# Last stage of a graph network on one core: TensorE's value products of a head in three runs instead of six

## The edit

In the step of a head's first tile (i = 0), TensorE's products with quads 6 and 7 of an earlier head, until now two runs with a turn and scores between, become one run after the turn of quad 3. In the step of the second tile (i = 1), the products of the head before, until now in the runs (0, 1), (2), (3), (4, 5), become (0, 1, 2) after the turn of quad 3, and (3, 4, 5) ahead of the turns of quad 7 and of the next tile's quad 0. No product stands any longer at the end of the step. The other engines' streams are as before, and so is every wait's meaning.

```diff
+                natural = i == 0 and tile(jj, HT * (h - 2))
                 scores(0)
                 turns(2, (3,))
-                if i == 1:
-                    products(1, (0, 1))
-                turns(2, (4,))
                 if i == 0:
-                    products(2, (6,))
-                turns(2, (5,))
+                    products(2, (6, 7))
+                else:
+                    products(1, range(3))
+                turns(2, (4, 5))
                 scores(1)
-                if i == 0:
-                    products(2, (7,))
-                if i == 1:
-                    products(1, (2,))
                 turns(2, (6,))
                 scores(2)
                 if i == 1:
-                    products(1, (3,))
+                    products(1, range(3, 6))
                 turns(2, (7,))
                 turns(1, (0,))
                 scores(3)
                 turns(1, (2,))
-                if i == 0 and tile(jj, HT * (h - 2)):
+                if natural:
                     head_natural(jj, h - 2)
                 turns(1, (1,))
-                if i == 1:
-                    products(1, (4, 5))
```

## The computation

```python
attn = jnp.einsum('nhc,mhc->hnm', q, k) / np.float32(np.sqrt(C))     # HEADS=4, C=32
mask = adj == 0.0
neg = jnp.where(mask[None], -jnp.inf, attn)
m = jnp.max(neg, axis=-1, keepdims=True)
...
e = jnp.where(mask[None], 0.0, jnp.exp(neg - jnp.where(all_inf, 0.0, m)))
denom = jnp.sum(e, axis=-1, keepdims=True)
alpha = e / jnp.where(denom == 0.0, 1.0, denom)
out = jnp.einsum('hnm,mhc->hnc', alpha, v)
```

## Baseline

| | |
|---|---|
| time, median of 3 runs | 2127.29 us (2124.14 to 2127.32) |
| the profiled execution, its time | 2123.39 us |
| its span | 2121.6 us |
| TensorE matmul (PE) busy | 2062.3 us, 97% |
| VectorE (DVE) busy | 1756.0 us, 83% |
| ScalarE (ACT) busy | 1343.5 us, 63% |
| 1400 to 1500 us, within the last stage: PE, DVE, ACT busy | 99.83, 86.15, 85.66 us |
| granted TensorE clock there | 1.00 |
| all turns of the last stage (L792) | 4,096 matmuls, 588.6 us |
| all value products (L809) | 4,096 matmuls, 300.2 us |

### Profiler output for the unedited kernel

The page is one execution under the profiler, slowest core; times in us unless marked ns, Lnnn a source line. Parts: engine busy times, 40 slices in busy tenths (PEclk is TensorE's granted clock), DMA queues, the critical chain, the costliest instruction groups (busy, mean ns, idle before and its releaser), DMA issues.

```text
span 2121.6 us, 36635 instructions
## 1 busy us (share of the span) xinstructions
PE 2062.3 (97%) x14080; PEld 1463.5 (69%) x14080; DVE 1756.0 (83%) x3583; ACT 1343.5 (63%) x1651; POOL 699.6 (33%) x384
## 2 busy tenths in 40 slices
PE   8999899979999999999899999999999999999997
PEld 3444588858888888887566666666666666666664
DVE  5998889967888888886788888888888888888885
ACT  0000277844444554552588888888888888888886
POOL 1333233220000000003544454544545446454421
PEclk9999999999999999999999999999999999999999
DMA  9888899957776777765522232222322223222200
GB/s 364 314 301 294 290 337 350 366 199 258 279 263 248 274 265 253 264 203 174 191 78 63 88 95 61 85 59 92 95 61 84 59 93 95 61 80 63 94 11 6
DMA packets 104621, 366.64 MB, mean 173 GB/s; under 512 B 9088, under 2 KB 31104, under 8 KB 100352
## 3 DMA queue, kind: packets, MB, share of 16 engines
q1 hardware_dynamic: 103680, 362.20, 49.4%
q0 software_dynamic: 768, 2.10, 0.3%
HBM read 353.78 MB, written 10.49 MB: 172 GB/s over the span
## 4 chain that ended last, share of the span: by engine, by line
PE 81%; DVE 10%; POOL 3%; ACT 2%; issue 2%; DMA 1%; SPq 1%; DVEq 0%; ACTq 0%; POOLq 0%
PE turned L792 21%; PE sums L809 11%; PE pair L773 11%; PE pair L608 10%; PE turned L671 5%; PE turned L680 5%; PE sums L680 5%; DVE low L1236 3%; PE pair L575 3%; PE pair L573 3%; PE pair L574 3%; DVE score L1463 2%; PE sums L818 1%; POOL rstd L1071 1%; POOL var_e L1069 1%
## 5 line engine op out<-in xcount | busy, mean ns | idle before, releaser
L792 PEld LDWEIGHTS turned<-ident,score 128*128 128x128 f32 x4096 | 458.6, 142 | 195.7 <-issue 105.7
L792 PE MATMUL turned<-ident,score 128*128 128x128 f32 x4096 | 588.6, 279 | 1.7 <-ACT probt L1028 1.6
L1019 ACT ACTIVATE score<-score,negmax 128x2048 f32<-128x2048 f32 x256 | 515.0, 2012 | 27.4 <-DVE negmax L1513 27.4
L1028 ACT COPY probt<-turned 128x512 f32<-128x512 f32 x704 | 396.0, 588 | 125.7 <-PE turned L792 122.7
L773 PE MATMUL pair<-keys,qs 128*128 128x512 f32 x1024 | 369.2, 442 | 5.5 <-DVE qmax L1463 3.1
L1471 DVE COPY probt<-turned 128x512 f32<-128x512 f32 x320 | 220.4, 689 | 133.1 <-PE turned L792 132.9
L1069 POOL TENSOR_SCALAR var_e<-mv 128x2 f32<-128x2 f32 (+1 forms) x48 | 40.1, 835 | 879.2 <-DVE mv L1405 460.9
L1463 DVE CUSTOM_DVE_ANT_0 score<-pair,mask 128x1024 f32<-128x1024 f32 x256 | 311.4, 1218 | 10.9 <-PE pair L773 7.8
L1463 DVE CUSTOM_DVE_ANT_0 score<-pair,xb 128x1024 f32<-128x1024 f32 x256 | 311.8, 1218 | 10.2 <-PE pair L773 8.7
L809 PE MATMUL sums<-probt,xa 128*32 128x256 f32 x4096 | 300.2, 388 | 0.0
L1126 POOL TENSOR_SCALAR mask<-rows 128x1024 bf16<-128x1024 f32 x64 | 233.2, 3644 | 99.6 <-DMA rows<-in_adj_rows 95.8
(11 more groups left out here) (139 smaller groups left out, 2737.2 us busy)
## 6 DMA issues: line engine op xcount, KB each, us to landing
raw<-in_adj_cols SPq DMA_DIRECT2D x128, 1024.0 KB, 5.2
rows<-in_adj_rows SPq DMA_DIRECT2D x32, 2048.0 KB, 7.5
cols<-in_adj_cols SPq DMA_DIRECT2D x128, 512.0 KB, 4.7
rows<-in_adj_rows SPq DMA_DIRECT2D x128, 512.0 KB, 4.6
qs<-q_dram SPq DMA_DIRECT2D x128, 64.0 KB
q_dram<-q_out SPq DMA_DIRECT2D x8, 512.0 KB, 4.8
rest_in<-rest_dram SPq DMA_DIRECT2D x16, 256.0 KB, 2.7
xa<-in_x SPq DMA_DIRECT2D x4, 512.0 KB, 10.8
```

The source lines that it names most:

```text
L792: mm = pe.transpose(turned[slot][:, m * P:(m + 1) * P], score[s % 2][:, t * P:(t + 1) * P], ident[:, :])
L1019: act.activation(score[s % 2][:, m], score[s % 2][:, m], ACT.Exp, bias=negmax3[:, s % 2:s % 2 + 1], accum_out=den3[:, h, half_, i:i + 1]). ...
L1028: act.copy(probt[:, 4 * q:4 * q + 4, i * P:(i + 1) * P], turned[take[s % STEPS, q][1] % 2][:, :].rearrange("p (m n) -> p m n", m=4))\
```

## A guess before measuring

It took TensorE's wait for ScalarE ahead of quad 3 as the bound: 16.82 us a head, 0.30 more, 19 us in all, or 13 us if merging saves a gap. It took 17 us: 2144 us, range 2124 to 2156 us.

## On the chip

The kernel now needs 0.88% more time.

The changed kernel took 2144.41 us (median of 4 runs, 2143.51 to 2145.02), the kernel before 2125.72 us in the same series: a ratio of 1.0088, interval 1.007 to 1.0105. It is 18.7 us slower, and the interval excludes 1. The profiled execution has a span of 2142.7 us against 2121.6.

What follows compares the result with a forecast made beforehand.

Steps and rivals of the forecast that it cites:

- a wait for ScalarE: TensorE, next step's quad 3: quad 7 is turned after 0.86 us of products, so ScalarE starts that much later and TensorE stops.
- The cycle of a head: Turn of quad 3 to quad 7 13.02 us, plus 3.80 us for ScalarE: 16.82 us a head, 0.30 more than before.
- a cover of 3.94 us: Time there is from quad 7's turn to quad 3's, of which ScalarE's copies and second exponential need some 3.80 us.
- What a merged run saves: TensorE's products: starting a run costs 0.21 us; three starts fewer make 0.63 us a head, 40 us in all without waits.
- that gap: Gap ahead of the second of two merged runs; if saved too, about 0.2 us more a head, 13 us in all.
- The forecast's 17 us of loss: Whole kernel: loss taken as 17 us, with 19 us from the cycle and 13 us if merging also saves the gap.
- The rival that the forecast named: ScalarE's chain is shorter or its work moves forward, quad 3 hardly waits: about 2092 us; chance of over 0.2% faster 0.17.

## Review

### Why the prediction was right

It gave 2144 us by a wait for ScalarE that would eat more than the shorter runs save. Measured were 2144.4 us, by that wait; the terms of its sum were off by some us each, in both directions.

A quad is four of the 128 x 128 blocks of exponentials that TensorE turns back and ScalarE or VectorE then copies out of PSUM; eight quads are a tile, and two tiles a head.

**Main cause.** The change put the products with quads 4 and 5 of a head ahead of the turn of quad 7 instead of at the end of the step. They had covered ScalarE, which after quad 7's turn copies it, takes its second exponential of 2.0 us and copies quad 0, before TensorE may turn quad 3 of the next tile. Now TensorE stands still ahead of quad 3, 0.90 us in each head and 58.0 us in all, where before it was 1.6 us in four waits. The move alone, with no runs merged, made the kernel 48 us slower (2174.3 us). With quad 7 turned ahead of the run instead of behind it, and nothing else altered, the wait was gone and the changed kernel fell from 2144.4 to 2111.0 us.

**The cycle of a head.** It was forecast as 13.02 us from quad 3 to quad 7 plus 3.80 us for ScalarE's chain, 16.82 us. Measured were 12.94 and 3.80, 16.74 us. The 3.80 us stood in the trace before, under a cover of 3.94 us, so one could read that only 0.14 us were to spare. It stayed 3.80 with the move alone.

**What a merged run saves.** It was taken as 0.21 us, the constant part of the run's own busy time, and the busy time of the products did fall by 39.2 us for 40 forecast. The engine also loses time ahead of a run: with two starts taken away and the products with quads 4 and 5 left at the end of the step (2099.5 us), a head without VectorE's closing work lost 0.54 us; with three taken away and quad 7 turned ahead of the run (2111.0 us) it lost 0.71 to 0.88. So a start costs 0.24 to 0.29 us. The forecast allowed for this: if merging also saved that gap, a head would get 0.2 us longer instead of 0.30. A head without closing work got 0.22 to 0.24 us longer.

**What was missed.** All 64 heads were taken to be alike. In two of each block VectorE closes the block before (gate, residual, norm), work that holds back its next mask, and with it TensorE's scores. Those heads rose from 16.90 and 16.52 to 17.17 and 17.02 us, by 0.27 and 0.50. The closing work held 11 us of the changed kernel (2133.3 us with it put where VectorE is idle); by the lengths of the heads it held 0.40 us a block before, 6 us, and 0.71 after, so some 5 us of the 19 lost are its. The other 14 or 15 are the wait for ScalarE. The forecast's 17 us of loss was a little too much for the one and nothing for the other, and it was added to a time before of 2127.3 us, which measured 2125.7 beside the changed kernel. So the closeness of its total is partly chance.

**The rival that the forecast named.** It was that ScalarE's chain would turn out shorter and leave 2092 us. The chain took 3.80 us before and after: it has no slack to give. The saving is real, though: the two merges that don't touch quad 7's turn gave 2099.5 us alone.

The Trainium skill, "Perfetto Trace Analysis", section "Identifying the Most-Contended Engine", says to work first on the engine with the highest occupancy, and to judge TensorE's headroom by the arithmetic it does and its weight loads rather than by its matmul busy time. This trace shows how far the occupancy goes: TensorE's matmul busy time, the highest of all engines, fell from 2062.3 to 2024.9 us and the time rose by 18.7. The same page's section "Optimization Strategy" says to look for the gaps on that engine and for what blocks it; that reading, of a gap of 0.90 us ended by ScalarE's copy, does agree with the runs.

### What to carry to other kernels

Before you gather small runs of work on a busy engine, ask what each of them hides: follow the chain from the last thing that the engine hands out before the run to the next thing that it needs back, and compare it with the time in between. Hand out first and compute after: the same three runs gave 2144 us with the turn behind a run and 2111 us with it ahead. And measure a round of the loop for each kind of round, since the rounds with extra work meet their own limit once the others get shorter.

### What the runs showed of the hardware

With VectorE's closing work moved and quad 7 turned first (2086.9 us), VectorE's sum of two pairs of numbers took 1.04 us instead of 0.15 in some heads; all 64 of them took 18.5 us against 9.6 before, which is ten times the extra 0.89. In all ten it began within 0.02 us of GpSimd's next mask, which GpSimd began when it had just issued the output's DMA. The Trainium skill, "SBUF — State Buffer", section "Who interferes with whom", says that a VectorE instruction with two SBUF inputs, as this one is, contends with a GpSimd instruction that reads SBUF, that the port pair they share is an exclusive lock, and that the order of issue decides who blocks.

The traces bear out that such instructions meet, but not that one waits for the whole of the other: the extra 0.89 us are less than the 3.6 us that one mask takes on average. The kernel with only the two merges (2099.5 us) shows it within one mask, for two operations of the closing work that both read two SBUF tensors, and without a DMA issued by GpSimd just ahead:

```profile
1332.67 3.63 POOL L1121 TENSOR_SCALAR xb<-rows 128x1024 bf16<-128x1024 f32 x1 [0.46 <-DMA rows<-in_adj_rows]
```
```profile
1332.74 1.11 DVE L1516 CUSTOM_DVE_ANT_0 dot_o<-att,gate_out 128x128 f32<-128x128 f32 x1
...
1333.90 0.35 DVE L1519 CUSTOM_DVE_ANT_0 dot_o<-rest_in,gate_skip,dots 128x128 f32<-128x128 f32 x1
```

The one that began 0.07 us after the mask took 1.11 us instead of 0.29. The next one began 1.23 us after it, while the mask still ran, and took its usual 0.35. Meeting the start is not enough either: in two blocks of the kernel of 2086.9 us the sum began in the same 0.01 us as a mask (at 1536.18 and 1919.61 us) and took 0.15. What in the first microsecond of a mask holds VectorE was not tried and stays open.
